# A residual sum written to DRAM: eight additions on GpSimd and one store, or an early store and one accumulating transfer

**Profile.** One profiled execution on the slowest core, in us unless ns is written; L12 is line 12 of the kernel. 1 busy time (PEld: TensorE's weight loads), 2 busy tenths in 40 slices (PEclk: granted clock), 3 DMA queues, 4 the chain that ended last, 5 costly groups with the idle time before them and its releaser, 6 DMA issues.

```text
span 733.5 us, 11466 instructions
## 1 busy us (share of the span) xinstructions
PE 669.5 (91%) x4111; PEld 519.6 (71%) x4111; DVE 445.3 (61%) x1043; ACT 290.8 (40%) x685; POOL 112.4 (15%) x114
## 2 busy tenths in 40 slices
PE   6978999999999996998858858799999999999997
PEld 3826577585666755788747757687888888888885
DVE  0047665556565564656777654687767667777773
ACT  0134313212132244442553314455555556666650
POOL 0021020110201000000204326111111222111110
PEclk9789999999999999999989869899999999999999
DMA  8939935336062400100500364799888788888834
GB/s 301 427 143 375 303 147 229 129 114 225 18 243 89 154 1 1 57 1 14 218 1 1 141 259 165 221 362 300 286 298 298 272 274 281 295 297 294 278 70 179
DMA packets 33048, 142.29 MB, mean 194 GB/s; under 512 B 9732, under 2 KB 11652, under 8 KB 26236
## 3 DMA queue, kind: packets, MB, share of 16 engines
q1 hardware_dynamic: 28860, 132.97, 49.7%
q0 software_dynamic: 4160, 8.94, 5.2%
HBM read 123.16 MB, written 18.95 MB: 194 GB/s over the span
## 4 chain that ended last, share of the span: by engine, by line
PE 57%; issue 21%; DVE 12%; POOL 4%; ACT 3%; DMA 1%; SPq 1%; DVEq 0%; POOLq 0%
PE bank L770 18%; PE bank L789 4%; PE bank L779 4%; PE bank L791 4%; PE bank L790 4%; PE bank L417 3%; PE bank L426 2%; POOL dispatched L1120 2%; POOL rstd L1066 1%; PE bank L515 1%; PE bank L727 1%; PE bank L516 1%; PE bank L517 1%; DVE stats L1149 1%; POOL x_all L1084 1%
## 5 line engine op out<-in xcount | busy, mean ns | idle before, releaser
L770 PE MATMUL bank<-scratch,stream 128*128 128x160 f32 x1024 | 146.0, 304 | 5.6 <-DVE scratch L1548 2.3
L770 PEld LDWEIGHTS bank<-scratch,stream 128*128 128x128 f32 x1024 | 143.3, 192 | 8.7 <-DVE scratch L1548 2.6
L1578 DVE TENSOR_TENSOR w2lo<-stream,w2hi 128x512 fp32r<-128x512 f32 x128 | 87.7, 685 | 38.6 <-ACT w2hi L1023 38.5
L1023 ACT ACTIVATE w2hi<-stream 128x512 fp32r<-128x512 f32 x128 | 77.1, 614 | 0.0
L789 PE MATMUL bank<-w2hi,h1hi 128*128 128x512 f32 x128 | 51.9, 406 | 0.4 <-ACT scratch L1029 0.4
L1132 POOL DMA_INDIRECT acc<-late,tokens x15 | 20.4, 1362 | 200.9 <-DVE late L1566 200.9
L1580 DVE TENSOR_TENSOR h1lo<-scratch,h1hi 128x128 fp32r<-128x128 f32 x128 | 37.4, 292 | 22.5 <-ACT h1hi L1031 22.5
L791 PE MATMUL bank<-w2hi,h1lo 128*128 128x512 f32 x128 | 50.1, 391 | 0.0
L790 PE MATMUL bank<-w2lo,h1hi 128*128 128x512 f32 x128 | 49.8, 389 | 0.0
L1066 POOL TENSOR_TENSOR rstd<-ve,mhalf 128x1 f32<-128x1 f32 x24 | 13.2, 551 | 226.7 <-DVE ve L1155 226.7
L1029 ACT ACTIVATE scratch<-bank 128x160 f32<-128x160 f32 x128 | 37.1, 290 | 24.0 <-PE bank L770 24.0
(11 more groups left out here) (237 smaller groups left out, 1239.9 us busy)
## 6 DMA issues: line engine op xcount, KB each, us to landing
stream<-w SPq DMA_DIRECT2D x32, 2048.0 KB, 8.4
stream<-ctx_tr SPq DMA_DIRECT2D x8, 2048.0 KB, 7.7
stream<-ctx_nat SPq DMA_DIRECT2D x8, 2048.0 KB, 7.6
dispatched<-stageB SPq DMA_DIRECT2D x1, 5120.0 KB, 28.8
late<-dispatched SPq DMA_DIRECT2D x15, 256.0 KB
stream<-wqkv SPq DMA_DIRECT2D x1, 3072.0 KB, 23.4
stage<-phi SPq DMA_DIRECT2D x8, 256.0 KB, 7.4
acc<-x_all SPq DMA_DIRECT2D x1, 2048.0 KB, 14.8
```

The lines of the kernel that those rows point to most:

```text
L770: last = nc.tensor.matmul(bank[2 + f % 2][:, 0:CAP], W1[q][:, k, f * P:(f + 1) * P], bufT[q][:, k, :], start=(k == 0), stop=(k == DK - 1))
L1023: nc.scalar.activation(w2hi[:, f, :], W2[q][:, f, :], ACT.Copy).then_inc(s["m_w2hi"], 1)
L1578: v.tensor_tensor(w2lo[:, f, :], W2[q][:, f, :], w2hi[:, f, :].bitcast(F32), ALU.subtract).then_inc(s["m_w2lo"], 1)
```

**Starting point.**

| what | number |
| --- | --- |
| time, median of three runs | 731.99 us |
| profiled execution: its time, its span | 735.63 us, 733.5 us |
| busy in the span: TensorE, VectorE, ScalarE, GpSimd | 91%, 61%, 40%, 15% |
| granted TensorE clock, mean | 0.96 |
| 384 to 418 us: TensorE busy, VectorE busy, GpSimd busy | 28.80, 25.54, 14.41 us of 34.00 |
| 418 to 432 us: TensorE busy, VectorE busy; DMA share, rate | 5.51, 8.45 us of 14.00; 0.96, 377 GB/s |
| 325 to 345 us: TensorE busy; DMA share | 19.05 us of 20.00; 0.00 |
| store `acc<-x_all`, 2048 KB, issue (417.76 us) to landing | 14.8 us |
| indirect addition to `acc` x30, up to 256 KB each, median to landing | 8.0 us |
| scatter to `dispatched` x16, median to landing | 3.0 us |

**Reference program.**

```
x = x + cross_attention(layernorm(x), context)
x = x + linear_attention(layernorm(x))
# the third layer
proj_out = attention(layernorm(x)) @ proj_weight.T
hidden_after_attn = x + proj_out
ln2 = layernorm(hidden_after_attn)            # -> router, buffers of the experts
top_p, top_i = top_k(softmax(ln2 @ router.T), 2)
moe_out = scatter_add(expert(ln2 rows) * gate) # 16 experts, 160 slots each
return hidden_after_attn + moe_out
```

**Patch.** The store of `x_all` to `acc` is issued as soon as all eight tiles of the second layer's result are in `x_all` (`b_x2`, last at 324.6 us), ahead of the first expert's weights on SyncE's queue. GpSimd makes no additions; after its eight powers it issues one transfer with addition of the whole of `z3_all` to `acc`. What waited for the store or for the additions, and the first writers of `rows_in` and `rows_out`, wait for that transfer.

```diff
@@ SyncE
             sp.dma_start(WprojT, wproj).then_inc(s["wlate_in"], 16)
+            sp.wait_ge(s["b_x2"], NT)
+            sp.dma_start(acc[0:ROWS, :].rearrange("(r p) d -> p r d", p=P), x_all[:, :, :]).then_inc(s["acc_in"], 16)
             sp.wait_ge(s["c_last"], 2)
             sp.dma_start(W1[0], ...)
...
-            sp.wait_ge(s["e_acc"], NT)
-            sp.dma_start(acc[0:ROWS, :].rearrange("(r p) d -> p r d", p=P), x_all[:, :, :]).then_inc(s["acc_in"], 16)
+            sp.wait_ge(s["acc_sum"], 16)
             sp.wait_ge(s["scattered"], 16 * NT * TOPK)
@@ ScalarE, before it writes an expert's output rows
+                wait(act, "acc_sum", 16)
                 wait(act, "m_rem", e + 1)
@@ GpSimd
             for r in range(NT):
                 rsqrt("e", r)
 
-                pool.wait_ge(s["e_h"], r + 1)
-                nc.gpsimd.tensor_tensor(x_all[:, r, :], x_all[:, r, :], z3_all[:, r, :], ALU.add).then_inc(s["e_acc"], 1)
+            pool.wait_ge(s["acc_in"], 16)
+            pool.dma_start(acc[0:ROWS, :].rearrange("(r p) d -> p r d", p=P), z3_all, accum_op=ALU.add).then_inc(s["acc_sum"], 16)
...
             pool.wait_ge(s["m_gate"], 1)
-            pool.wait_ge(s["acc_in"], 16)
+            pool.wait_ge(s["acc_sum"], 16)
             for e in range(E - 1):
```

**Forecast.** The prediction took VectorE and TensorE in turn to hold the eight-tile loop from 384 to 418 us. 2.5 us inside it plus 0.96 us on the last tile, about 3.5 us, gave 728.5 us, range 725.5 to 735.

**Effect.** Faster: a run takes 0.74% less time than it did.

| | before | after |
| --- | --- | --- |
| median of 11 runs each, same chip | 731.25 us (729.95 to 734.23) | 725.28 us (724.19 to 729.35) |
| ratio after to before, 95% interval | | 0.9926 (0.9904 to 0.9947) |
| profiled execution: time, span, mean granted clock | 735.63, 733.5 us, 0.960 | 725.28, 723.2 us, 0.972 |
| first addition into `z3_all` | 384.40 us | 380.56 us |
| last norm of the loop ends | 418.02 us | 410.79 us |

The rows from the first addition on are times within the profiled execution. The ratio is a gain of 5.4 us on 731.25 (3.9 to 7.0). The two spans differ by 10.3 us, but 3.84 us of that is there before either kernel has come to the changed loop, while TensorE's clock is granted differently.

A forecast was written before the change was run, and what follows sets the result against it.

The forecast's parts named there:

- The main cause: Norm loop, VectorE's last step: GpSimd's addition beside it excludes it on SBUF, 1.50 us instead of 0.54.
- The size of that term: Norm loop: 0.96 us per norm, 7.7 us in all; 2.5 us regained inside, 0.96 us on the last tile.
- The gain reached the end: After the loop: scatters and TensorE should both move up and carry the gain of about 3.5 us to the end.
- the store and the accumulate: Store moves to 325 us, DMA empty; accumulate starts near 414 us, its sum not needed before 457.20 us.
- The danger named for the other side: Accumulate keeps GpSimd or its queue busy past 434 us, scatters ten microseconds late, near 738 us; chance of slower 0.17.
- GpSimd's work for that transfer: Before the scatters: GpSimd writes eight tiles' descriptors in 8 to 10 us, at about 1 us per 128 rows.
- the scatters move up by the gain alone: At routing's end: routing releases the scatters at 433.82 us; they should move up and carry the gain.
- a wait of 0.31 us for these rows: Start of expert 1: loads of its rows follow the scatters by one transfer and hold it by only 0.31 us.

**Why the prediction was right, and which steps were off.**

**The main cause was named, and it is the measured one.** The prediction said that each GpSimd addition of 128x512 lengthens the last step of VectorE's norm, from 0.54 to 1.50 us, because the two exclude each other on SBUF. After the change, which takes these additions away, the step takes 0.55 us and the loop of the eight norms 3.4 us less. With the additions alone put back into the changed kernel, writing a tile that nobody reads, the step took 1.50 us again, the way from the loop's start to the scatter indices 45.55 us instead of 42.19 (45.58 in the kernel before), and the kernel 728.08 us instead of 725.28. The Trainium skill has this in "SBUF — State Buffer", section "SBUF: two separate sides": VectorE and GpSimd share one pair of SBUF ports, as an exclusive lock held for a whole instruction. The trace agrees in kind: an addition from 390.86 to 392.14 us, and beside it a VectorE step that starts at 390.92 and ends at 392.42 us. It does not agree to the letter: the step ends 0.28 us behind the addition, sooner than the 0.55 us that it takes alone, so by these records it was not held off to the addition's end.

**The size of that term was right.** Eight additions at 0.96 us each lengthen VectorE's steps by 7.7 us. The prediction capped this by what TensorE stood idle in the loop, and estimated 2.5 us inside the loop plus 0.96 us on the last tile, 3.5 us. Measured from the first addition into `z3_all`, the last step of the last norm begins after 32.14 us in the kernel before and after 29.68 us in the kernel after, 2.46 us sooner, and it is 0.93 us shorter besides: 3.4 us in all. Most of the 7.7 us was hidden behind TensorE, which in the kernel after sets the pace, 4.08 us per tile in the middle of the loop. The 2.5 us was an estimate without a sum behind it, so that it came out this close is in part luck.

**The gain reached the end, as said.** The kernel before with eight tiny fills added ahead of the loop and the kernel after were both profiled at a mean granted clock of 0.972, and both began the loop at 380.5 us. The first came to its scatter indices 3.3 us later and to its end 3.3 us later. It has the additions and the late store, and its first scatter was as close behind the indices as in the kernel after; so neither the store's move nor the scatters added to the 3.3 us.

**Off the path, as said: the store and the accumulate.** The early store lands in 7.2 us in an idle stretch; the accumulating transfer of 2 MB landed 16 us before its first waiter. Without it the kernel took 725.29 us, with it 725.28. The danger named for the other side, that it holds up the scatters, came in a small form only: the first three scatters landed a median of 7.4 us after their issue instead of 3.0, but the last five in 2.8 us with it and without, and the loads of expert 1's rows wait for the last one.

**Missed, without harm: GpSimd's work for that transfer.** The prediction put it at 8 to 10 us, from about 1 us for each scatter of 128 rows. The record shows 1.81 us. The rate of an indirect transfer does not carry over to a plain one. The landing took 21.0 us beside 4 MB of weights, where the plain store had taken 14.8 us.

**Missed: that the scatters move up by the gain alone.** The prediction took 433.82 us for the moment at which routing releases them; the indices begin at 429.98 us, and the first scatter starts late behind them. The scatters moved by 2.7 us more, since the first started 1.13 us behind its indices instead of 3.84. Eight tiny fills put ahead of the loop in the kernel before, or one transfer of 2 KB behind its additions, do the same. What goes with the lateness is an 8 KB instruction fetch: in both profiles of the kernel before one starts between the indices and the first scatter, about 1.7 us behind the indices, and in the six profiles without the lateness none does. The Trainium skill, "Runtime: NRT & Kernel Launch", section "Instruction fetch mechanics", has the sequencer fetch its next block by a DMA queue of its own while it executes the current one, mostly hidden; here the fetch was followed by a scatter 2.7 us late, so, if it is the cause, it was not hidden. But nearly none of it reached the end: 728.29 us with the small transfer (ratio 0.9980, 0.9957 to 1.0003) and 729.82 us with the fills (0.9996, 0.9972 to 1.0021), because TensorE is busy with expert 0 until after the rows have landed. The prediction read a wait of 0.31 us for these rows as what holds expert 1; it is hardly more than that, and in the second profile of the kernel before it is not there at all.

**The remainder, whose cause stays open.** The forecast was 728.5 us and the change measured 725.28, 0.2 us below the range of 725.5 to 735. By the ratio the gain was 5.4 us (3.9 to 7.0), where the loop gives 3.4. The other 2 us go with TensorE's granted clock. Among executions whose mean clock was 0.972 the kernel before took 728.41 us (median of seven) and the kernel after 724.87 us (median of six): 3.5 us, the loop's gain. This comparison is no finer than about 1 us: at that clock the kernel after with the additions put back took 727.49 us (median of eight), 2.6 us above the kernel after and 0.9 below the kernel before.

The kernel before had that clock in 7 of 76 executions and the kernel after in 6 of 11; most others stood at 0.959 to 0.969. The small transfer had it in 7 of 12 and the additions put back in 8 of 12, against 6 of 39 of the unchanged kernel on the same chip; the fills in 4 of 12 against 1 of 17 on theirs, and the kernel after without the accumulating transfer or with a small one in its place in 10 of 21 against 0 of 20 on theirs. So each of these kernels, with and without the additions, had the higher clock more often than the unchanged kernel. The sooner first scatter is common to them all, but the profiles do not bear it out as the cause. They show the clock's losses in two places. One is ahead of the loop: it began at 379.1 to 380.6 us in the four profiles with a mean of 0.972 and at 384.4 to 384.8 us in the four below, and no scatter has run by then. The other is around expert 1, where the granted clock was 0.81 over 18 us in the kernel before and 1.00 in the kernel after; with the small transfer, and so with the sooner scatter, it was 0.91 from 460 to 480 us, the same as in the second profile of the kernel before, and both took 301.7 us from the indices to the end. The five profiles without this loss took 300.3 to 300.5 us there, the first one of the kernel before 303.5. Whether about 2 us of the 5.4 are the change's work or the luck of the executions was not shown.

**What to carry to other kernels.**

GpSimd work on SBUF that is off the critical path can still lengthen it, if it runs beside VectorE instructions that are on it: compare the mean of an instruction with its mean elsewhere on the same shape before calling such work free. What is gained is capped by the next engine in the loop: here 8 times 0.95 us became 3.4 us. If a sum is wanted only in DRAM, a transfer with addition can make it out of sight, provided that its landing has many microseconds of slack. And where two kernels differ by under 1%, compare profiles of equal mean clock, stage by stage: here 3.84 us of the 10.3 us between the two spans lay ahead of the changed loop.

**What the runs showed of the hardware.**

- A GpSimd addition and a VectorE `tensor_scalar`, both 128x512 in fp32 on SBUF, started 0.06 us apart: the addition takes 1.28 us and the other 1.50 us instead of 0.55 us.
- An accumulating transfer of 2 MB from SBUF to DRAM costs GpSimd 1.81 us and lands after 21.0 us beside 4 MB of loads; a plain store of the same bytes took 7.2 us alone and 14.8 us beside the same loads.
- Eight one-column fills of 0.1 us each, in idle time, at 358.5 us, let the first scatter at 427.22 us start 1.15 us behind its indices instead of 3.84. Without the fills an 8 KB instruction fetch lay between the indices and the scatter, with them none did.
- Eight profiles of kernels that differ little ahead of the loop came to its first addition at 379.1 to 380.6 us (four, mean granted clock 0.972) or at 384.4 to 384.8 us (four, 0.960 to 0.965).
